# First layer's attention: ring units spread singly around scores and sums, roots in five parts, scaling behind the maxima

**Profile.** How to read it: one execution, slowest core, us unless ns; L and a number is a source line. 1 busy time by engine, 2 the same in 40 slices (tenths; PEclk the granted TensorE clock), 3 DMA queues, 4 the chain that set the end, 5 groups by cost and what they waited for, 6 DMA issues and landing times. The chain is left out here.

```text
span 2016.6 us, 35699 instructions
## 1 busy us (share of the span) xinstructions
PE 1638.1 (81%) x13083; PEld 824.3 (41%) x13083; DVE 1230.5 (61%) x2142; ACT 899.8 (45%) x1457; POOL 770.9 (38%) x425
## 2 busy tenths in 40 slices
PE   1777798798898988989899893438998888888887
PEld 1455354353544535445354432125653333233333
DVE  6422876867667576675766623841166777767773
ACT  0111265364554635646454550022325555555555
POOL 1502744646556564565647684450007100000000
PEclk9888699898999989999899996758998999989998
DMA  4122200000000000000000001042321000000000
GB/s 158 53 82 85 47 12 8 10 22 7 19 11 15 20 7 21 11 16 19 7 20 12 12 12 58 27 137 80 93 72 45 27 28 14 17 28 28 28 1 21
DMA packets 59157, 69.96 MB, mean 35 GB/s; under 512 B 13274, under 2 KB 42862, under 8 KB 58094
## 3 DMA queue, kind: packets, MB, share of 16 engines
q1 hardware_dynamic: 54894, 59.31, 9.6%
q0 software_dynamic: 4096, 8.40, 1.6%
HBM read 43.48 MB, written 19.53 MB: 31 GB/s over the span
## 5 line engine op out<-in xcount | busy, mean ns | idle before, releaser
L1480 POOL TENSOR_TENSOR a_prob_sum<-a_prob_sum,a_prob 128x1024 f32<-128x1024 f32 (+2 forms) x224 | 498.9, 2227 | 233.5 <-ACT a_prob L1428 212.6
L1428 ACT ACTIVATE a_prob<-a_st,a_table 128x512 f32<-128x512 f32 (+3 forms) x640 | 352.3, 625 | 358.4 <-PE a_st L1306 221.5
L1526 DVE TENSOR_REDUCE a_maxima<-a_ring 128x16 f32<-128x512 f32 (+3 forms) x640 | 352.7, 599 | 132.4 <-PE a_ring L1238 101.0
L1922 DVE TENSOR_REDUCE a_maxima<-a_mx 128x1 f32<-128x512 f32 (+3 forms) x640 | 350.4, 603 | 118.5 <-PE a_mx L1910 83.1
L2179 ACT ACTIVATE a_prob<-a_st 128x1024 f32<-128x1024 f32 (+1 forms) x320 | 270.8, 899 | 194.2 <-PE a_st L2079 115.6
L1333 PE MATMUL a_ot<-a_prob,a_values 128*64 128x512 f32 (+3 forms) x1280 | 287.4, 567 | 0.0
L1238 PE MATMUL a_ring<-a_k_hi,a_q_hi 64*128 64x512 f16 (+3 forms) x640 | 165.2, 375 | 92.3 <-DVE a_maxima L1526 69.2
L1910 PE MATMUL a_mx<-a_ks,a_qs 64*128 64x512 bf16 (+3 forms) x640 | 170.7, 365 | 49.3 <-DVE a_maxima L1922 48.5
L2095 PE MATMUL a_ot<-a_prob,a_values 128*32 128x512 f32 (+3 forms) x1280 | 167.0, 577 | 0.0
L1306 PE MATMUL a_st<-a_q_hi,a_k_hi 64*128 64x512 f16 (+4 forms) x704 | 136.5, 343 | 0.0
L1306 PE MATMUL a_st<-a_q_lo,a_k_hi 64*128 64x512 f16 (+4 forms) x704 | 135.4, 341 | 0.0
(11 more groups left out here) (253 smaller groups left out, 2653.2 us busy)
## 6 DMA issues: line engine op xcount, KB each, us to landing
a_rden<-rden_wide SPq DMA_DIRECT2D x64, 128.0 KB, 2.9
f_w<-in_w SPq DMA_DIRECT2D x28, 256.0 KB, 2.9
expert_in<-zeros SPq DMA_DIRECT2D x5, 1024.0 KB, 10.3
f_rows<-expert_in SPq DMA_DIRECT2D x16, 256.0 KB, 3.2
a_values<-values_all SPq DMA_DIRECT2D x8, 512.0 KB
expert_out<-f_result SPq DMA_DIRECT2D x16, 256.0 KB, 2.4
shared_w<-in_w SPq DMA_DIRECT2D x12, 256.0 KB, 2.9
parts<-p_part_t SPq DMA_DIRECT2D x6, 512.0 KB, 2.7
```

The source lines that it names most:

```text
L1428: e = act.activation(prob[:, s % NPROB, a, c0:QW], ps_st[s % 2][:, a, c0:QW], ACT.Exp, bias=table[x][:, a, at:at + 1])
L1480: pool.tensor_tensor(into[:, :, c0:QW], into[:, :, c0:QW], here[:, :, c0:QW], ALU.add).then_inc(added, 2 if r == TPQ - 2 else 1)
L1526: dve.reduce_max(maxima[:, qt // TPQ, a, qt % TPQ, at:at + count], bank[:, 0:hi - lo].rearrange("p (w k) -> p w k", k=WINDOW), AX_X).then_ ...
L1922: dve.reduce_max(own.maxima[:, qt // TPQ, a, qt % TPQ, n:n + 1], bank[:, 0:hi - lo], AX_X).then_inc(done, 1)
```

**Timings so far.**

| what | value |
|---|---|
| time, median of 3 runs | 2017.52 us (2015.04 to 2018.24) |
| the profiled execution's own time | 2018.44 us |
| its span | 2016.6 us |
| TensorE matmuls busy | 1638.1 us (81%) |
| VectorE busy | 1230.5 us (61%) |
| ScalarE busy | 899.8 us (45%) |
| GpSimd busy | 770.9 us (38%) |

**Computes.**

```python
q = _l2norm(q) * q_scale
k = _l2norm(k) * k_scale
sim = jnp.einsum('bhid,bhjd->bhij', q, k) * ATTN_SCALE
sim = sim + dist[None, None] * slopes[None, :, None, None]
sim = jnp.where(causal_mask[None, None], neg, sim)
attn = jax.nn.softmax(sim, axis=-1)
out = jnp.einsum('bhij,bhjd->bhid', attn, v)
out = out.transpose(0, 2, 1, 3).reshape(b, n, HEADS * DIM_HEAD)
return out @ w_out
```

**Change tried.** Units are no longer gathered over two slots. Each slot has its own first units (maxima, turned rows, denominators) and second units (projections, transposes, outputs), in the ring in that order. On TensorE an even slot is: first units, its score, second units, the next slot's score; an odd slot is: first units, one sum, second units, one sum. On VectorE, the inverse of the denominators and the scaling of outputs stand behind the slot's units, not ahead of them. The first part of the inverse roots is cut in two, five parts in all, and the slots at which the side work is made move by one or two.

```diff
-        self.newton = {qk + 2 * NQB + 2 + k: k for k in range(NEWTON + 1)}
-        self.norm = {qk + 2 * NQB + NEWTON + 3 + g: g for g in range(NQB)}
+        self.newton = {qk + 2 * NQB + 2 + k: k for k in range(NEWTON + 2)}
+        self.norm = {qk + 2 * NQB + NEWTON + 4 + g: g for g in range(NQB)}
...
-AFTER_FIRST0 = Ahead0(19)
-NEXT0 = Ahead0(11)
+AFTER_FIRST0 = Ahead0(20)
+NEXT0 = Ahead0(9)
 FIRST_V_AT0 = {QK_UNITS0 + u: u for u in range(V_UNITS0)}
-FIRST_TRANS_AT0 = {15 + g: g for g in range(NQB)}
-V_AT0 = {4 + u: u for u in range(V_UNITS0)}
+FIRST_TRANS_AT0 = {16 + g: g for g in range(NQB)}
+V_AT0 = {2 + u: u for u in range(V_UNITS0)}
...
-    for n in range(0, total, 2):
+    for n in range(total):
         while n == NS0 and ring.at % RING0:
             ring.skip()
-        ones = [ahead_of_sums(n), ahead_of_sums(n + 1)]
-        twos = behind_sums(n) + behind_sums(n + 1)
-        out.append((n, *divmod(n, NS0), ones[0], []))
-        out.append((n + 1, *divmod(n + 1, NS0), ones[1], twos))
+        out.append((n, *divmod(n, NS0), first_units(n), second_units(n)))
...
+                def score(m):
+                    x, s = divmod(m, NS0)
+                    if x == 2:
+                        return
+                    if SLOTS0[s][1] == 0:
+                        pe.wait_ge(row_loaded[SLOTS0[s][0]], 64 * i + 32 * x + 32)
+                    if m >= 2 or not first:
+                        pe.wait_ge(exp_done, begun + m - 1)
+                    scores(x, s)
+
+                def weigh(m):
+                    if (m < 0 and first) or m >= 2 * NS0:
+                        return
+                    x, s = divmod(m, NS0)
+                    pe.wait_ge(exp_done, begun + m + 1)
+                    if SLOTS0[s][1] == 0 and not (first and m == 0):
+                        pe.wait_ge(ot_read, i * (2 * NQB) + NQB * x + SLOTS0[s][0])
+                    weighted(x % 2, s)
+
                 for n, x, s, one, two in slots0(first, last)[0]:
                     for unit in one:
                         put(unit, base, 2 * i + unit.what[0], i)
-                    if n % 2 == 0 and x < 2:
-                        if s == 0:
+                    if n % 2 == 0:
+                        if s == 0 and x < 2:
                             pe.wait_ge(null_loaded[x], 16 * i + 16)
-                        for m in (n, n + 1):
...
-                            scores(x, m % NS0)
-                    if n % 2 == 1:
-                        for m in (n - 3, n - 2):
...
-                            weighted(px % 2, ps)
+                        score(n)
+                    else:
+                        weigh(n - 3)
                     for unit in two:
                         put(unit, base, 2 * i + unit.what[0], i)
+                    if n % 2 == 0:
+                        score(n + 1)
+                    else:
+                        weigh(n - 2)
...
-                done = 3 * part
+                done = (0, 2, 3, 6, 9)[part]
...
                     link(dve.tensor_scalar(square.bitcast(I32), ssq[:, :].bitcast(I32), 1, None, ALU.logical_shift_right))
+                elif part == 1:
                     dve.tensor_scalar(half, ssq[:, :], -0.5, None, ALU.mult)
...
-                    if s in INVERT_AT0 and is_born(x, INVERT_AT0[s], first):
-                        invert(i * (2 * NQB) + outs_before(x, INVERT_AT0[s]))
-                    if s in SCALE_AT0 and is_born(x, SCALE_AT0[s], first):
-                        scale_out(SCALE_AT0[s], i * (2 * NQB) + outs_before(x, SCALE_AT0[s]))
                     for unit in one:
...
                             take(unit, base, 2 * i + unit.what[0], i)
+                    if s in INVERT_AT0 and is_born(x, INVERT_AT0[s], first):
+                        invert(i * (2 * NQB) + outs_before(x, INVERT_AT0[s]))
+                    if s in SCALE_AT0 and is_born(x, SCALE_AT0[s], first):
+                        scale_out(SCALE_AT0[s], i * (2 * NQB) + outs_before(x, SCALE_AT0[s]))
```

More of the change, by code:

```diff
@@ L944, in slots0, with first_units @@
     total = 2 * NS0 + (TAIL0 if last else 0)
-    def ahead_of_sums(n):
+    def first_units(n):
         x, s = divmod(n, NS0)
@@ L966, in ahead_of_sums, with second_units @@
         return one
-    def behind_sums(n):
+    def second_units(n):
         x, s = divmod(n, NS0)
@@ L1634, in _ @@
                 sums(0, g)
-            for part in range(NEWTON + 1):
+            for part in range(NEWTON + 2):
                 inverse_roots(0, part)
```

**Outcome.** New time over old: 1.0025, so close to no change.

The changed kernel takes 2021.42 us (median of 41 runs, 2012.31 to 2032.84) against 2017.01 us before, taken anew in 41 runs beside it: a ratio of 1.0025, 95% interval 1.0015 to 1.0036. It is slower by 0.25%, where 1982 us was forecast. The profiled execution took 2019.43 us, with a span of 2017.6 us.

What follows compares the result with a forecast made beforehand. The prediction took TensorE to set the pace in the first layer's attention, losing time mostly to waits for free ring banks. From 2017.5 us it took 45 and added 10, giving 1982 us, range 1950 to 2014.

Steps and rivals of the forecast that it cites:

- Bank waits before the maxima products fall by 45 us.: TensorE's waits for free ring banks before maxima products: 15 us less at transposes' low halves, 30 us less at reductions.
- Scaling behind the maxima is a gain, new waits at the outputs cost 10 us.: VectorE's output scaling stops holding up maxima, partly within the 30 us; earlier outputs, later scaling and remaining bank shortages cost 10 us.
- The way to the other side: Output products wait for scaling, 1.5 us more at each of 32, bank waits merely move: 2035 us; chance of slower 0.11.
- A gain that was left in the range: TensorE's matmul clock: shorter stalls may give back a few us, not counted in the sum.

**Why the prediction was wrong.**

**The main cause: the inverse of the denominators was moved behind its slot's units, and that costs the changed kernel 32 us.** The inverse is the reciprocal of the softmax denominators, on VectorE. With that one step put back ahead of the units, and everything else as changed, the kernel took 1989.39 us (ratio to before 0.985, interval 0.983 to 0.987) instead of 2021.42 us (ratio 1.0025; by the two ratios the cost is 35 us, the two were not timed beside each other). So all else in the change is a gain of 1.5%, 30 us, and the late inverse turned it into a loss of 0.25%. The four ways to place the two steps of VectorE, on TensorE's changed order:

| inverse | scaling | time, us | VectorE's wait for the DMA, us | idle before outputs / maxima, us |
|---|---|---|---|---|
| behind | behind (the change) | 2021.42 | 55.1 | 46.4 / 52.5 |
| ahead | ahead | 2002.51 | 29.2 | 13.0 / 67.5 |
| ahead | behind | 1989.39 | 17.4 | 24.1 / 51.1 |
| behind | ahead | 2094.28 | 105.8 | 27.7 / 90.2 |

The two steps do not add up singly: the late inverse costs 32 us with the scaling behind and 92 us with the scaling ahead, and the scaling behind is worth 13 us with the inverse ahead and 73 us with it late. The main wait is for what the inverse starts.

The mechanism is in two timelines of the same stretch of work, VectorE's inverse and what follows from it (start, length, instruction, [idle before]; SPq is the queue that issues the DMAs; most rows between are left out). First the changed kernel:

```profile
661.33 1.08 PE L1272 MATMUL a_ring<-a_prob_sum,a_ones 128*64 128x512 f32 x4
...
672.86 0.75 DVE L1542 SCALAR_TENSOR_TENSOR a_q_lo<-a_ring,scales_s,a_q_hi 128x512 f16<-128x512 f32 x1 [1.57 <-ACT a_q_hi L1412]
673.53 0.74 DVE L1542 SCALAR_TENSOR_TENSOR a_k_lo<-a_ring,scales_s,a_k_hi 128x512 f16<-128x512 f32 x1
674.19 0.93 DVE L1602 RECIPROCAL a_rden_rows<-a_den_rows 8x128 f32<-8x128 f32 x1
...
675.15 0.29 SPq L1144 DMA_DIRECT2D rden_wide<-a_rden_rows  x1
...
676.43 1.15 SPq L1149 DMA_DIRECT2D a_rden<-rden_wide  x2
...
680.34 0.90 DVE L1608 TENSOR_TENSOR a_out_t<-a_out_raw,a_rden 128x512 f32<-128x512 f32 x1 [2.89 <-DMA a_rden<-rden_wide]
681.17 1.27 DVE L1535 TENSOR_REDUCE a_maxima<-a_ring 128x16 f32<-128x512 f32 x2
681.90 0.97 PEld L1286 LDWEIGHTS a_ring<-a_w_out,a_out_t 128*128 128x128 f32 x8 [1.21 <-DVE a_maxima L1535]
681.90 1.16 PE L1286 MATMUL a_ring<-a_w_out,a_out_t 128*128 128x128 f32 x8 [0.81 <-DVE a_maxima L1535]
```

Then the kernel with the inverse alone put back ahead:

```profile
653.00 1.08 PE L1272 MATMUL a_ring<-a_prob_sum,a_ones 128*64 128x512 f32 x4
...
661.66 0.93 DVE L1602 RECIPROCAL a_rden_rows<-a_den_rows 8x128 f32<-8x128 f32 x1
...
662.62 0.29 SPq L1144 DMA_DIRECT2D rden_wide<-a_rden_rows  x1
...
663.85 1.15 SPq L1149 DMA_DIRECT2D a_rden<-rden_wide  x2
...
664.53 0.75 DVE L1542 SCALAR_TENSOR_TENSOR a_q_lo<-a_ring,scales_s,a_q_hi 128x512 f16<-128x512 f32 x1 [1.34 <-ACT a_q_hi L1412]
665.20 0.74 DVE L1542 SCALAR_TENSOR_TENSOR a_k_lo<-a_ring,scales_s,a_k_hi 128x512 f16<-128x512 f32 x1
...
668.05 4.58 POOL L1489 TENSOR_TENSOR a_prob_sum<-a_prob_sum,a_prob 128x1024 f32<-128x1024 f32 x2 [2.33 <-ACT a_prob L1437]
668.73 2.22 DVE L1608 TENSOR_TENSOR a_out_t<-a_out_raw,a_rden 128x512 f32<-128x512 f32 x1
...
672.45 1.05 PE L1286 MATMUL a_ring<-a_w_out,a_out_t 128*128 128x128 f32 x8
```

Behind the units the inverse starts 12.9 us after the denominators' first matmul (661.33 to 674.19), since it queues behind the slot's maxima and, in this slot, behind the transposes, for which VectorE itself waits; ahead of them it starts 8.7 us after (653.00 to 661.66). Over all 32 outputs the means are 9.2 and 6.2 us. What hangs on it has nearly a fixed length: a store and, behind it, the load in two halves, on average 5.8 us from the inverse's start to the last landing in the changed kernel and 5.9 us with the inverse back ahead. In the changed kernel VectorE then stands idle for 2.89 us with the next reductions behind it, and TensorE waits 0.81 us for a free bank; in the other the scaling starts with no idle time before it and the output product waits for nothing.

Point by point:

- *"Bank waits before the maxima products fall by 45 us."* Right, and nearly to size: 92.3 to 52.5 us, of it 16 us at the low halves of the transposes, where 15 were forecast, and 24 us at the reductions, where 30 were. The runs confirm the reason: with scores and sums kept in whole pairs again, and the output products one slot later, the kernel took 2031.56 us against 2016.71 us with the output products one slot later alone, and the waits for the low halves of the transposes rose from 4.4 to 16.8 us.
- *"Scaling behind the maxima is a gain, new waits at the outputs cost 10 us."* The charge of 10 us is the step that failed. I treated the inverse and the scaling as one item, and priced only what the scaling holds up. The scaling behind the maxima is indeed a gain: 2002.51 to 1989.39 us with the inverse ahead in both. The inverse behind them is a loss of 32 us, since it delays the start of a DMA chain of 5.8 us. Idle time at the output products grew by 38 us where 10 were charged, so TensorE's idle time fell by 3 us in all (142 to 140, rounded) and not by 35.
- *The way to the other side* was named right (the output waits for its scaling each time), but only half of its reason: I had TensorE coming two microseconds earlier, and not the inverse coming three later. From denominators to output product TensorE went from 21.6 us to 17.6 us on average, four microseconds and not two, and the slack between the end of the scaling and the output product from 7.2 to 0.46 us. Both moves ate the same slack. Putting the output one slot later removed most of the wait at the output (46.4 to 15.4 us) and still left the time at 2016.71 us, because VectorE's own wait for the DMA stayed (57.7 us). Slack on TensorE does not mend a late start on VectorE. The 2035 us named there do not follow from their own terms: 32 outputs at 1.5 us are 48 us, and on top of bank waits that merely move this gives 2066 us.
- *A cost that was not in the sum:* cutting pairs of like matmuls. A pair of sums takes 2.03 us cut and 1.87 us whole, a pair of scores 1.83 and 1.73 us; over the added cuts, those between projections at 0.19 us among them, about 21 us as an estimate. The trace agrees in size: counting time at the lower clock at half, TensorE's time outside idle gaps grew by an estimated 26 us, with 173 more places where the tile shape changes (438 to 611). The Trainium skill, TensorEngine Tiling (Array Packing), section Key Properties, says that changing the tiling mode drains TensorE. The trace fits that, since scores, sums and projections stand there as 64 by 128, 128 by 64 and 128 by 128 tiles, and already in the kernel before an uncut pair of scores took 1.73 us where a matmul of the same tile shape followed (a maxima product, 67 pairs) and 1.83 us where one of another shape did (a sum, 13 pairs). It does not show a drain itself, and no run here splits the price into drain and other causes.
- *A gain that was left in the range:* the granted clock from 290 to 1190 us rose from 0.95 to 0.97 (its two levels are 1.2 and 2.4 GHz, so less time was spent at the lower one), worth an estimated 17 us: outside idle gaps TensorE passed 122 us at the lower clock before and 87 us after. That time as a whole rose by 8 us (904 to 912), so cuts and clock in part cancel.

In sum: the changed TensorE order with its moved slots gave 16 us (2018.92 to 2002.51), scaling behind the maxima 13 us (to 1989.39), the inverse behind them took 32 us back (to 2021.42), within 3 us of the kernel before beside these runs (2018.92). What stays open: the same VectorE move on the kernel before cost 13 us (2031.94 us) though idle before its output products rose by only 5 us. Most of the rest can be estimated from more and hidden idle gaps (143 to 171, about 7 us), but no run singles it out; and the roots in five parts and the moved slots were not run alone.

**What to carry to other kernels.**

When a step moves behind other work, ask what hangs on its end, not only what it holds up: the start of a chain of fixed length (here a reciprocal, a store and a load, 5.8 us) did best ahead of work that merely frees buffers, and the chain's far end, which may have to wait, did best behind that work. When a change moves a producer later and its consumer earlier, take both from the same slack and compare with what there was. Interleaving unlike matmuls to cover a wait has a price of its own at each cut, to be read from start-to-start times of cut and whole runs. And idle gaps in a trace tell only part of a wait: look at their number too, and at the clock outside them.

**What was not expected of the hardware.**

- A cut between unlike matmuls costs TensorE 0.10 us for each pair of scores, 0.16 us for one of sums and 0.19 us for one of projections at full clock, with no idle time shown: it hides in "busy". For scores it is the change of tile shape that costs: an uncut pair took the same 0.10 us more (1.83 against 1.73 us) wherever a matmul of another shape followed it.
- The same scaling of 128 by 512 took 0.68 us at the least and 2.22 us when it began 0.68 us after a GpSimd addition (rows above). With the inverse alone put back its median was 2.0 us, against 0.69 us before the change, and the kernel was still 1.5% faster than before, though its output products waited 20.9 us for the scaling. The Trainium skill, SBUF — State Buffer, section SBUF: two separate sides, says that a VectorE instruction with two SBUF inputs and a GpSimd one that reads SBUF exclude each other for a whole instruction; that timeline fits, and no run here took GpSimd's additions away.
- Waiting with work behind it is dearer than the wait: with the scaling ahead and the inverse behind, VectorE's idle time for the DMA nearly doubled, from 55.1 to 105.8 us, and the kernel slowed by 73 us (2021.42 to 2094.28). About half of that, an estimated 38 us, is TensorE's clock: the granted clock from 290 to 1190 us fell from 0.97 to 0.93 as the stalls became more.
